# Two attention layers on one core: early input statistics, split input loads and a new slot plan

## What was changed

The statistics of the next input no longer wait for the load of the whole input into its own buffer. Eight chunks of 128x512 are loaded one by one into the two staging slots of the normalised values (slots 22 to 36), and VectorE takes their statistics at slots 25 to 39. The input itself and the residual copy are loaded by halves of the positions, and their buffers and semaphores are split by half. The coefficients of the norm are computed on GpSimd after its power, with one more GpSimd operation than VectorE had used. The cast of a normalised chunk to f16 goes from ScalarE to VectorE. ScalarE does a slot's exponentials before that slot's normalising, and VectorE its row maximum before the work on the norms. Fills, projections, "g", "u" and the units of layer 1 get new slots; a piece may now stand in the slots of a neighbouring period, and the qkv products of one head pair go by halves of the positions.

```diff
-L1_AT = {26: 0, 29: 1, 32: 2, 35: 3, 40: 4, 43: 5, 48: 6, 51: 7}
+L1_AT = {28: 0, 31: 1, 36: 2, 39: 3, 44: 4, 47: 5, 52: 6, 57: 7}
...
-FILL_AT = {1: (4, 5, 6, 11, 12, 13), 2: (16, 17, 18, 19, 33, 36), 3: (37, 39, 42, 45, 47, 50),
-           PAIRS: (64, 65, 66, 67, 69, 71)}
-PROJ_AT = ((0, 1, 2, 3), (7, 8, 9, 10))
-G_AT = ((19, 20, 20, 21), (21, 22, 22, 23))
-U_AT = (25, 25, 26, 27, 28, 28, 29, 30)
+FILL_AT = {0: (60, 62, 64, 66, 74, 75), 1: (5, 10, 11, 12, 14, 16), 2: (17, 24, 25, 30, 35, 38),
+           3: (40, 42, 46, 49, 51, 54)}
+PROJ_AT = ((-2, -1, 0, 1), (6, 7, 8, 9))
+G_AT = ((18, 19, 19, 20), (20, 21, 22, 23))
+U_AT = (26, 27, 28, 29, 30, 31, 32, 33)
...
-GN1_MEANS, GN1_SUMS, GN1_SCALES, GN1_COEFS = 11, (12, 13), 13, 14
-Z1_AT = {14: (0, 1), 15: (2, 3), 16: (4, 5), 17: (6, 7)}
-X_LOAD = 52
-GN0_STATS = {55: (0, 1, 2, 3), 56: (4, 5, 6, 7)}
-GN0_MEANS, GN0_SUMS, GN0_SCALES, GN0_COEFS = 56, (57, 58), 58, 59
-Z0_AT = {59: (0, 1), 60: (2, 3), 61: (4, 5), 62: (6, 7)}
-Y_LOAD = 63
-WM_LOAD, WU_LOAD, WP_LOAD = 12, 24, 34
+GN1_MEANS, GN1_SUMS, GN1_SCALES = 10, (12, 14), 14
+Z1_AT = {15: (0, 1), 16: (2, 3), 17: (4, 5), 18: (6, 7)}
+STAT_LOADS = {22 + 2 * j: j for j in range(8)}
+GN0_STATS = {25 + 2 * j: j for j in range(8)}
+GN0_MEANS, GN0_SUMS, GN0_SCALES = 39, (41, 43), 43
+X_LOADS = {42: 0, 58: 1}
+Z0_AT = {54: (0,), 55: (1,), 56: (2,), 57: (3,), 60: (4, 5), 61: (6, 7)}
+Y_LOADS = {56: 0, 66: 1}
+WM_LOAD, WU_LOAD, WP_LOAD = 12, 24, 36
...
+                def load_chunk(b, j):
+
+                    if j < 2:
+                        sp.wait_ge(z_lo, z_rows(0, b, 0))
+                    else:
+                        sp.wait_ge(gn_chain, NORM_NO[(0, b)] * (2 * CT + GN_CHAIN) + j - 1)
+                    sp.dma_start(zst[:, j % 2, :], of_batch(x, b)[:, j % CT, cols_of(j // CT)])\
+                      .then_inc(chunk_loaded[j % 2], DMA_INC)
...
-                    if s == X_LOAD and b >= 0 and has_next(b):
-                        sp.wait_ge(z32_done, z_rows(0, b, Z_CHUNKS))
+                    if s in STAT_LOADS and b >= 0 and has_next(b):
+                        load_chunk(b + 1, STAT_LOADS[s])
+                    if s in X_LOADS and b >= 0 and has_next(b):
+                        h = X_LOADS[s]
+                        sp.wait_ge(z32_done, z_rows(0, b, CT * h + CT))
                         if has_l1(b):
-                            sp.wait_ge(scores_done, unit_no(1, b - 1, TT - 1) + 1)
-                        sp.dma_start(xin_v, x[b + 1].rearrange("(c p) t -> p c t", p=P)).then_inc(x_loaded, DMA_INC)
+                            sp.wait_ge(scores_done, unit_no(1, b - 1, CT * h + CT - 1) + 1)
+                        sp.dma_start(xin_v[:, h], of_batch(x, b + 1)[:, :, cols_of(h)]).then_inc(x_loaded[h], DMA_INC)
...
                         if n >= 2:
                             act.wait_ge(z_lo, n - 1)
-                        nc.scalar.activation(zst[:, n % 2, :], src[:, i % CT, cols_of(i // CT)], ACT.Identity,
-                                             scale=gn[:, 8, i % CT:i % CT + 1], bias=gn[:, 9, i % CT:i % CT + 1])\
-                          .then_inc(z32_done, 1)
-                        act.wait_ge(z32_done, n + 1)
-                        nc.scalar.activation((z0, z1)[layer][:, 0, i % CT, cols_of(i // CT)], zst[:, n % 2, :], ACT.Copy)\
-                          .then_inc(z_hi, 1)
+                        nc.scalar.activation(zst[:, n % 2, :], src, ACT.Identity, scale=gn[:, 8, c:c + 1],
+                                             bias=gn[:, 9, c:c + 1]).then_inc(z32_done, 1)
 
                 for b, s in ALL_SLOTS:
                     if earlier(b, s, 1) in UNIT_NO:
                         split_hi(UNIT_NO[earlier(b, s, 1)])
+                    if (b, s) in UNIT_NO:
+                        exponentials(UNIT_NO[(b, s)], *unit_at(b, s))
                     if has_l1(b):
                         normalise(1, b - 1, Z1_AT.get(s, ()))
                     if has_next(b):
                         normalise(0, b + 1, Z0_AT.get(s, ()))
-                    if (b, s) in UNIT_NO:
-                        exponentials(UNIT_NO[(b, s)], *unit_at(b, s))
...
+                def input_stats(b, j):
+
+                    c, half = j % CT, j // CT
+                    if b == 0:
+                        dve.wait_ge(x_loaded[half], DMA_INC)
+                        stats(xin_v[:, half, c, :], c, half)
+                    else:
+                        dve.wait_ge(chunk_loaded[j % 2], ((b - 1) * CT + j // 2 + 1) * DMA_INC)
+                        stats(zst[:, j % 2, :], c, half)
+
+                def z_his(layer, b, chunks):
+                    for i in chunks:
+                        n = z_rows(layer, b, i)
+                        dve.wait_ge(z32_done, n + 1)
+                        v.tensor_copy((z0, z1)[layer][:, 0, i % CT, cols_of(i // CT)], zst[:, n % 2, :]).then_inc(z_hi, 1)
...
-                def rough_rsqrt(k):
+                def norm_coefs(k):
+
+                    def step(i, ins):
+                        ins.then_inc(pool_chain, 1)
+                        pool.wait_ge(pool_chain, k * POOL_CHAIN + i)
+
+                    neg_mean, g_var, rough, t = (gn[:, i, :] for i in (2, 4, 5, 6))
                     pool.wait_ge(evacuated, EVAC_NO[("gn",) + NORMS[k] + (1,)] + 1)
-                    g.tensor_tensor(gn[:, 5, :], gn[:, 4, :], neg_half, ALU.pow).then_inc(pow_out, 1)
+                    step(1, g.tensor_tensor(rough, g_var, neg_half, ALU.pow))
+                    step(2, g.tensor_tensor(t, rough, rough, ALU.mult))
+                    step(3, g.tensor_tensor(t, t, g_var, ALU.mult))
+                    step(4, g.tensor_scalar(t, t, -0.5 * ZSC, 1.5 * ZSC, ALU.mult, ALU.add))
+                    g.tensor_tensor(gn[:, 8, :], t, rough, ALU.mult).then_inc(z_coef, 1)
+                    pool.wait_ge(z_coef, 2 * k + 1)
+                    g.tensor_tensor(gn[:, 9, :], neg_mean, gn[:, 8, :], ALU.mult).then_inc(z_coef, 1)
```

More of the change, by code:

```diff
@@ L119, with later @@
         UNIT_NO[_slot] = len(UNIT_NO)
[L122 to L142, removed]
+def later(b, s):
+    return b + s // SLOTS, s % SLOTS
+GROUPS_AT = {slot: [] for slot in ALL_SLOTS}
+for _b in range(B):
+    for _half in range(2):
+        for _o in range(CT):
+            GROUPS_AT[later(_b + 1, PROJ_AT[_half][_o])].append(("proj", _b, _half, _o))
+            GROUPS_AT[later(_b + 1, G_AT[_half][_o])].append(("g", _b, _half, _o))
+    for _m in range(TT):
+        GROUPS_AT[later(_b + 1, U_AT[_m])].append(("u", _b, _m))
+    for _p in range(PAIRS):
+        for _j in range(FILL):
+            GROUPS_AT[later(_b - (_p == 0), FILL_AT[_p][_j])].append(("qkv", _b, _p, _j))
 def second_products_at(b, s):
@@ L166, in sums_at @@
     return found
-PIECES_AT = {slot: sums_at(*slot) + second_products_at(*slot) + groups_at(*slot) for slot in ALL_SLOTS}
+PIECES_AT = {slot: sums_at(*slot) + second_products_at(*slot) + GROUPS_AT[slot] for slot in ALL_SLOTS}
 PIECES = [piece for slot in ALL_SLOTS for piece in PIECES_AT[slot]]
@@ L236 @@
 RING0, RING1 = 3, 2
-GN_CHAIN = 6
+GN_CHAIN = 3
+POOL_CHAIN = 4
 def build(nc, x, w, y, consts, scratch, scratch_b, scratch_wide):
@@ L269, in build @@
         small = sb("small", 184)
-        xin_v = xgbuf[:, :].rearrange("p (c t) -> p c t", c=CT)
-        g_s = f16(xgbuf[:, :]).rearrange("p (s c t) -> p s c t", s=2, c=CT)
+        xin_v = xgbuf[:, :].rearrange("p (h c t) -> p h c t", h=2, c=CT)
+        g_s = f16(xgbuf[:, :]).rearrange("p (h s c t) -> p h s c t", h=2, s=2, c=CT)
         x1 = xzbuf[:, 0:CT * T].rearrange("p (c t) -> p c t", c=CT)
@@ L355, in build @@
         w0_split, w0_stored = sem("w0_split"), sem("w0_stored")
-        x_loaded = sem("x_loaded")
+        x_loaded = [sem(f"x_loaded_{h}") for h in range(2)]
         wmu_split, wmu_stored = sem("wmu_split"), sem("wmu_stored")
@@ L375, in _ @@
                 load_weights(wp0t, "p0_t", loaded_wp0)
-                sp.dma_start(xin_v, x[0].rearrange("(c p) t -> p c t", p=P)).then_inc(x_loaded, 16)
+                for h in range(2):
+                    sp.dma_start(xin_v[:, h], x[0].rearrange("(c p) t -> p c t", p=P)[:, :, h * HALF:h * HALF + HALF])\
+                      .then_inc(x_loaded[h], 16)
                 sp.wait_ge(w0_split, CT)
@@ L559, in _ @@
                 v.tensor_tensor(b_out0, pv[:, 0:4], bp0_in, ALU.add)
-        y_stored = sem("y_stored")
-        resid_loaded = sem("resid_loaded")
+        y_stored = [sem(f"y_stored_{h}") for h in range(2)]
+        resid_loaded = [sem(f"resid_loaded_{h}") for h in range(2)]
+        chunk_loaded = [sem(f"chunk_loaded_{i}") for i in range(2)]
         w_qk_loaded, w_v_loaded = sem("w_qk_loaded"), sem("w_v_loaded")
@@ L577, in build @@
         gn_in, gn_chain = sem("gn_in"), sem("gn_chain")
-        pow_out, z_coef = sem("pow_out"), sem("z_coef")
+        pool_chain, z_coef = sem("pool_chain"), sem("z_coef")
         z32_done, z_hi, z_lo = sem("z32_done"), sem("z_hi"), sem("z_lo")
```

(91 more changed lines are left out.)

## The program it belongs to

```python
def _L0_conv_ref(x, norm_w, norm_b, qkv_w, qkv_b, proj_w, proj_b):      # x (8, 512, 32, 32)
    xn = group_norm(x, norm_w, norm_b)                                  # 32 groups, eps 1e-5
    qkv = jnp.einsum('oc,bchw->bohw', qkv_w, xn).reshape(B, 3 * C, T) + qkv_b[None, :, None]
    q, k, v = jnp.split(qkv.reshape(B * heads, 3 * ch, T), 3, axis=1)   # heads = 8, ch = 64
    w = jnp.einsum('bct,bcs->bts', q * scale, k * scale)
    a = jnp.einsum('bts,bcs->bct', jax.nn.softmax(w, axis=-1), v)
    return x + jnp.einsum('oc,bchw->bohw', proj_w, a.reshape(B, C, H, W)) + proj_b[None, :, None, None]

def _L1_conv_ref(x, gn_gamma, gn_beta, q_w, q_b, k_w, k_b, v_w, v_b, proj_w, proj_b):
    hn = group_norm(x, gn_gamma, gn_beta)                               # 32 groups, eps 1e-6
    q, k, v = (conv1x1(hn, m, c).reshape(b, c, h * w) for each of the three)
    attn = jax.nn.softmax(jnp.einsum('bci,bcj->bij', q, k) * scale, axis=-1)
    return x + conv1x1(jnp.einsum('bcj,bij->bci', v, attn).reshape(b, c, h, w), proj_w, proj_b)
```

## The kernel as it stood

| | |
|---|---|
| time, median of 3 runs | 3122.53 us (3119.84 to 3124.54) |
| profiled execution: its time, its span | 3126.32 us, 3124.5 us |
| TensorE matmuls busy | 2701.7 us (86%) |
| ScalarE, GpSimd, VectorE busy | 1909.1 (61%), 1843.7 (59%), 1408.8 us (45%) |
| mean granted TensorE clock | 0.928 |

### Profiler output for the unedited kernel

The page is one execution under the profiler, slowest core; times in us unless marked ns, Lnnn a source line. Parts: engine busy times, 40 slices in busy tenths (PEclk is TensorE's granted clock), DMA queues, the critical chain, the costliest instruction groups (busy, mean ns, idle before and its releaser), DMA issues.

```text
span 3124.5 us, 61548 instructions
## 1 busy us (share of the span) xinstructions
PE 2701.7 (86%) x25344; PEld 1695.0 (54%) x25344; DVE 1408.8 (45%) x2896; ACT 1909.1 (61%) x2704; POOL 1843.7 (59%) x1220
## 2 busy tenths in 40 slices
PE   8577599987899798997899878996989978998688
PEld 6345354664457554664546644564546645466346
DVE  4243463355524554345634555345643456245403
ACT  1485677547764577556775577655775567755441
POOL 0375667557765577556774477655775567745441
PEclk7698799998999899998999989998999989999889
DMA  5297786588666786667856776667866778566612
GB/s 180 74 167 144 160 158 124 114 159 154 136 122 129 145 167 140 123 140 151 159 115 126 152 159 134 128 126 141 168 141 117 148 150 154 116 126 123 135 28 68
DMA packets 1315863, 421.80 MB, mean 135 GB/s; under 512 B 1251456, under 2 KB 1300736, under 8 KB 1312128
## 3 DMA queue, kind: packets, MB, share of 16 engines
q1 hardware_dynamic: 1315584, 417.87, 67.0%
HBM read 92.72 MB, written 23.07 MB: 37 GB/s over the span
## 4 chain that ended last, share of the span: by engine, by line
PE 66%; DVE 10%; ACT 9%; DMA 5%; POOL 4%; issue 3%; POOLq 0%; ACTq 0%; DVEq 0%; SPq 0%
PE work L712 36%; PE scores L712 10%; PE work L786 10%; PE scores L739 7%; ACT probs L891 3%; DMA probs_t<-probs_hl 3%; DVE small L964 3%; PE work L761 2%; ACT z_staging L937 2%; POOL probs_hl L1136 2%; ACT probs_hl L901 2%; DVE gn_stats L1047 2%; DMA wide<-w_wide 1%; POOL nat L1141 1%; DVE small L1082 1%
## 5 line engine op out<-in xcount | busy, mean ns | idle before, releaser
L1136 POOL TENSOR_TENSOR probs_hl<-probs,probs_hl 128x1024 f16<-128x1024 f32 x576 | 1227.7, 2139 | 195.3 <-ACT probs_hl L901 191.6
L964 DVE TENSOR_REDUCE small<-scores 128x1 f32<-128x1024 f32 x576 | 701.7, 1218 | 1023.7 <-PE scores L739 606.4
L891 ACT ACTIVATE probs<-scores,small 128x1024 f32<-128x1024 f32 x576 | 688.1, 1195 | 743.1 <-DVE small L969 718.4
L901 ACT ACTIVATE probs_hl<-probs 128x1024 f16<-128x1024 f32 x576 | 604.0, 1049 | 25.4 <-DMA probs_t<-probs_hl 17.5
L739 PE MATMUL scores<-nat 64*128 64x512 f16 x3072 | 418.1, 410 | 230.6 <-ACT probs L891 227.6
L1147 POOL TENSOR_TENSOR att_u<-pv_staging,att_u 128x256 f16<-128x256 f32 (+1 forms) x171 | 97.4, 580 | 593.7 <-DVE pv_staging L995 593.7
L786 PE MATMUL work<-probs_t,nat 128*64 128x256 f16 x6144 | 386.8, 286 | 39.8 <-DMA probs_t<-probs_hl 39.8
L739 PEld LDWEIGHTS scores<-nat 64*128 64x128 f16 x3072 | 137.9, 99 | 460.9 <-ACT probs L891 191.9
L786 PEld LDWEIGHTS work<-probs_t,nat 128*64 128x64 f16 x6144 | 361.4, 117 | 48.0 <-issue 43.0
L712 PE MATMUL work<-probs_t,att_u 128*128 128x128 f16 x6144 | 369.0, 224 | 8.5 <-DMA probs_t<-probs_hl 4.7
L712 PEld LDWEIGHTS work<-probs_t,att_u 128*128 128x128 f16 x6144 | 362.9, 101 | 12.7 <-ACT staging L923 5.0
(11 more groups left out here) (109 smaller groups left out, 2461.9 us busy)
## 6 DMA issues: line engine op xcount, KB each, us to landing
wide<-w_wide SPq DMA_DIRECT2D x24, 1024.0 KB, 5.5
xin_g<-x SPq DMA_DIRECT2D x8, 2048.0 KB, 9.3
wqkv_pair<-w_pairs SPq DMA_DIRECT2D x32, 512.0 KB, 4.8
x_z<-x SPq DMA_DIRECT2D x8, 2048.0 KB, 9.4
y<-x_z SPq DMA_DIRECT2D x32, 512.0 KB, 3.3
probs_t<-probs_hl SPq DMA_TRANSPOSE x576, 4.4
wqkv_pair<-w_pairs SPq DMA_DIRECT2D x32, 256.0 KB, 3.8
x_z<-w_qkv_t SPq DMA_DIRECT2D x1, 3072.0 KB, 14.9
```

Of the source, the lines that this page charges most:

```text
L891: nc.scalar.activation(probs32[k % P32_SLOTS], scores[:, k % BANKS0, :, :].rearrange("p a t -> p (a t)"), ACT.Exp, bias=exp_bias[:, k % BA ...
L901: nc.scalar.activation(probs_hi[k % BOTH_SLOTS], probs32[k % P32_SLOTS], ACT.Copy).then_inc(hi_done, 1)
L964: v.tensor_reduce(neg_max[:, k % BANKS0:k % BANKS0 + 1], scores[:, k % BANKS0, :, :], AX.XY, ALU.max, negate=True).then_inc(neg_max_done, 1)
L1136: g.tensor_tensor(probs_lo[k % BOTH_SLOTS], probs32[k % P32_SLOTS], probs_hi[k % BOTH_SLOTS], ALU.subtract).then_inc(lo_done, 1)
```

## Timing with the edit

Change in run time: -3.9%.

The changed kernel takes 2998.45 us (median of 4 runs, 2992.41 to 3005.0) against 3121.69 us before: a ratio of 0.9605, 95% interval 0.9582 to 0.9628, so 123 us less. The profiled execution took 2995.82 us with a span of 2994.0 us; the mean granted clock rose from 0.928 to 0.956.

A forecast was written before the change was run, and what follows sets the result against it. TensorE bounds most of a period, except where the next input is loaded and normalised. There 16.5 us idle time plus 5.9 us from the clock make 22 us a period, 154 over seven: 3122 - 154 = 2968 us, range 2895 to 3045.

The forecast's parts named there:

- What bounds the stretch: Where the next input is loaded, measured and normalised, TensorE idles 26.5 of 60 us, waiting for channel means and exponentials.
- What stays of the idle time: In the load and normalising stretch, 10 us of TensorE's 26.5 us idle time stay, for three reasons.
- VectorE waiting for ScalarE in the normalising slots: In slots that normalise chunks, VectorE now waits for ScalarE; one of three reasons for the 10 us that stay.
- six small GpSimd operations for the coefficients: In the norm's coefficients, six GpSimd operations, each under 1.16 us, come in; one reason for the 10 us that stay.
- the late second half of the input: The input's second half arrives shortly before its use; one reason for the 10 us that stay.
- What the clock gives back: In the 60 us stretch, the clock gives back about 1.3 + 2.1 + 2.5 = 5.9 us of TensorE busy time.
- The rest of the period: Outside the stretch no loss was counted: net 22 us a period, over seven periods 154 us.
- What makes the gain: In the stretch, early statistics, casts moved to VectorE and TensorE work between normalising slots save 16.5 us idle time a period.
- The cast: In normalising, eight casts to f16 of 0.63 us each, 5.0 us, go from ScalarE to VectorE.
- The way to the slower side: Cast locks VectorE to ScalarE, row maxima late in ten normalising slots, 5 us a period lost: about 3160 us; slower 0.07.

## Looking back

### Why the prediction held, and where two of its terms were wrong

The kernel went from 3122 to 2998 us because TensorE stands idle less in the stretch where the next input is measured and normalised: in one period 26.5 us of idle time became 8.7 us, and the granted clock, 0.65 in the worst 20 us of that stretch, is now 0.83 there. Three parts of the change, each measured on top of those before it, make 102 of the 123 us: the order inside a slot 23 us, the early statistics 36 us, and the new plan of the slots 43 us. The forecast was 2968 us, 30 us lower, within a range that reached up to 3045 us.

- **What bounds the stretch: right.** The prediction said that TensorE waits there for the means, behind the load and eight statistics, and for exponentials on a ScalarE that was busy 19.65 of 20 us. With the statistics taken early, in the old plan of the slots, the wait for the means fell from 79.9 to 34.2 us over the span; with the new plan on top the wait for exponentials fell from 193.1 to 96.4 us.
- **What stays of the idle time: right in size, for one of its three reasons.** It was put at 10 us of the 26.5; the trace shows 8.7 us in that period and 9.7 us as a mean of six. Three costs were counted for it. The first, VectorE waiting for ScalarE in the normalising slots, is there: it leads to the longest wait that is left, 5.0 us (below). That the sum of the three came out so near is in part luck, since the other two, six small GpSimd operations for the coefficients (2.0 us together) and the late second half of the input, did not show: in five whole periods ScalarE, which reads both, has no wait for either among its waits. With the coefficients on GpSimd and the loads by halves added to the new order inside the slot, the kernel took 3088.01 us against 3098.85, not more; which of the two makes that gain was not tried.
- **What the clock gives back: right.** It was put at 5.9 us a period, as busy time that shrinks at full speed. As a mean of five whole periods, with the same matmuls, TensorE's busy time fell by 5.8 us while the mean granted clock of these periods rose from 0.95 to 0.99.
- **The rest of the period: the term that was missing.** The forecast was 22 us a period and 154 us in all; 18.1 us a period and 123 us in all came. (The period is 362.7 us, not the 358 us that the prediction names; the sum did not use it.) The sum took the 300 us outside the stretch as unchanged. But pieces that leave a stretch must stand somewhere else, and new waits came there: as means, 15.8 us of idle time were saved in the stretch and 12.3 us in the whole period, so about 3.5 us were lost again. One of the new waits was isolated. The last of layer 1's eight "u" products had moved to one slot before the second product that reads its low part, and TensorE waited 2.5 us for GpSimd, which makes that part, in each of eight periods, 20.2 us in all. With that one product a slot earlier the wait was 7.7 us over the span and the kernel took 2988.62 us, 10 us less. The rest was not taken apart by a run. The trace shows where the largest piece stands: in the 40 us right behind the stretch TensorE was idle 1.5 us before and is idle 5.2 us now, 2.7 us of it for exponentials and 2.5 us for a transposing DMA.
- **What makes the gain: partly wrong.** The prediction named three causes: the early statistics, the cast moved to VectorE, and TensorE work between the normalising slots. It left out the order inside the slot. With ScalarE doing its exponentials ahead of the normalising, and VectorE the row maximum ahead of the norm's work, and nothing else changed, the kernel took 3098.85 us, 23 us less, and TensorE's wait for exponentials fell from 227.6 to 172.6 us. The two moves were not tried apart. For ScalarE the trace of the kernel before shows what stood in the way: a slot's two chunks, four operations, stand between the high part of one unit and the exponentials of the next, and the exponentials are what frees a score bank, the buffer that TensorE needs for its next scores (timeline; start us, us, operation):

```profile
1437.68 1.06 ACT L901 ACTIVATE probs_hl<-probs 128x1024 f16<-128x1024 f32 x1
1438.76 0.81 ACT L937 ACTIVATE z_staging<-xin_g,small 128x512 f32<-128x512 f32 x1
1439.60 0.63 ACT L941 ACTIVATE z<-z_staging 128x512 f16<-128x512 f32 x1
1440.14 0.80 ACT L937 ACTIVATE z_staging<-xin_g,small 128x512 f32<-128x512 f32 x1
1440.97 0.63 ACT L941 ACTIVATE z<-z_staging 128x512 f16<-128x512 f32 x1
1441.50 1.19 ACT L891 ACTIVATE probs<-scores,small 128x1024 f32<-128x1024 f32 x1
```

- **The cast: smaller than its place in the argument.** With the cast put back on ScalarE the changed kernel took 3013.91 us, 15 us more, and in the old plan, with late statistics, the same edit cost 11 us; neither step is clear of its uncertainty. ScalarE saves 0.63 us for each of 128 casts, 81 us in all, but on VectorE a cast may wait for GpSimd (below).
- **The way to the slower side came in part.** It was that VectorE, locked to ScalarE by the cast, would bring row maxima late, and that nothing of the stretch would be saved. The lock is there: VectorE idles up to 2.1 us behind ScalarE's chunk in layer 0's slots of the period. In the first four of these slots, with one chunk each and a second product of layer 1 of 5.5 us among them, TensorE waits 1.5 us. In the last two, with two chunks each, the lock lies on the chain of work that TensorE waits for, from the chunk over cast, row maximum, exponentials and evacuation to 5.0 us of idle time (chain that ended last; start us, us, operation):

```profile
1388.50 0.71 ACT z_staging L959
...
1389.24 1.60 DVE z L1081 x2
1390.84 1.14 DVE small L982
...
1392.26 0.02 ACT probs L911
...
1393.55 0.59 ACT staging L943
...
1394.18 6.89 PE work L732 x96
```

With the cast back on ScalarE the wait in the same place was not shorter but 7.2 us.

### What to carry to other kernels

When each engine runs a fixed list in order, look at every stretch in which the busiest engine of the kernel waits, and ask which operation in the list of the releaser stands ahead of the one that is waited for and need not: putting the exponentials first, and the row maximum that they need, was worth 23 us and moved no work to another engine or slot. A stretch that saturates a helper engine is thinned by starting its inputs early and by giving the main engine other work beside it, and the two were worth much the same here (36 us, and 43 us for the whole new plan). When pieces move to new slots, add to the sum the distance from each moved piece to its first reader, since one slot too few cost about 10 us.

### What the runs showed of the hardware

In these traces some operations of VectorE took many times their shortest length while GpSimd worked. In the kernel before, the first of the four operations on the coefficients, a product of two SBUF operands of 128x4, took 1.90 us beside a GpSimd operation that ended at 1438.11; the next one took 0.16 us (timeline):

```profile
1435.99 2.12 POOL L1136 TENSOR_TENSOR probs_hl<-probs,probs_hl 128x1024 f16<-128x1024 f32 x1
1436.23 1.90 DVE L1082 TENSOR_TENSOR small<-small 128x4 f32<-128x4 f32 x1
1438.16 0.16 DVE L1083 SCALAR_TENSOR_TENSOR small<-small 128x4 f32<-128x4 f32 x1
```

Its 16 executions took 0.153 us at the shortest and 1.899 us as a median. On GpSimd, behind the power of 1.00 us, the same kind of operation takes 0.20 us each time. The f16 cast behaves likewise in the kernel after: 0.43 us alone, 1.24 us where it began inside a GpSimd subtraction that ended at 1385.51 (timeline of both engines):

```profile
1383.84 0.43 DVE L1081 CAST z<-z_staging 128x512 f16<-128x512 f32 x1 [2.07 <-ACT z_staging L959]
...
1384.35 1.16 POOL L1196 TENSOR_TENSOR z<-z_staging,z 128x512 f16<-128x512 f32 x1 [1.12 <-DVE z L1081]
...
1384.55 1.24 DVE L1081 CAST z<-z_staging 128x512 f16<-128x512 f32 x1 [0.28 <-ACT z_staging L959]
```

The Trainium skill, page "SBUF — State Buffer", section "SBUF: two separate sides", says that VectorE and GpSimd share one pair of ports as an exclusive lock: where GpSimd meets a VectorE operation in a two-port mode, or one with two SBUF inputs while GpSimd's own operation reads SBUF, whichever starts first holds the pair for its whole instruction, and the other blocks. The trace agrees: both slow operations began inside GpSimd's instruction and end within 0.3 us of its end. The product of coefficients has two SBUF inputs; that the cast runs in a two-port mode is not shown by any run here. It bears on where to put work: a cast taken off ScalarE for VectorE was not free beside GpSimd's subtractions of 1.16 and 2.13 us (1.05 us as a median in layer 1 against 0.43 us alone), and an operation taken off VectorE for GpSimd spared VectorE a block of up to 1.9 us.
